# Unread TensorE products ahead of 23 steps of a small vision model

**Trace summary.** How to read it: one execution, slowest core, us unless ns; L and a number is a source line. 1 busy time by engine, 2 the same in 40 slices (tenths; PEclk the granted TensorE clock), 3 DMA queues, 4 the chain that set the end, 5 groups by cost and what they waited for, 6 DMA issues and landing times.

```text
span 224.1 us, 2981 instructions
## 1 busy us (share of the span) xinstructions
PE 189.6 (85%) x936; PEld 105.4 (47%) x937; DVE 123.4 (55%) x320; ACT 111.2 (50%) x249; POOL 72.7 (32%) x155
## 2 busy tenths in 40 slices
PE   0699997999999999927588999999999947728964
PEld 0366654666545565412353655655555422314343
DVE  0021241269397978587536676475066788753651
ACT  0031252615365458333642567867653587464671
POOL 1015231778702052100121023456223376254200
PEclk9999999999999999997555999999999995575785
DMA  6999999960000079700000000000000000000001
GB/s 159 226 208 211 231 216 361 402 288 7 0 1 0 0 274 423 288 0 0 0 0 0 1 3 1 0 0 3 0 0 0 3 1 0 0 0 0 0 23 40
DMA packets 10473, 18.91 MB, mean 84 GB/s; under 512 B 850, under 2 KB 8154, under 8 KB 9690
## 3 DMA queue, kind: packets, MB, share of 16 engines
q1 hardware_dynamic: 9540, 17.93, 27.4%
q10 hardware_dynamic: 918, 0.79, 1.4%
HBM read 18.39 MB, written 0.33 MB: 84 GB/s over the span
## 4 chain that ended last, share of the span: by engine, by line
PE 66%; DMA 9%; ACT 8%; SPq 7%; DVE 5%; issue 3%; POOL 2%; DVEq 0%; POOLq 0%; ACTq 0%
PE bank L405 57%; DMA x_sb<-in_xk 9%; SPq L364 5%; PE bank L410 4%; PE bank L694 1%; SPq L372 1%; PE bank L628 1%; DVE prod L1177 1%; ACT prod L963 1%; ACT kvb L843 1%; ACT pe L859 1%; PE bank L588 1%; POOL y_sb L1037 1%; SPq L368 1%; ACT yT_sb L730 1%
## 5 line engine op out<-in xcount | busy, mean ns | idle before, releaser
L405 PE MATMUL bank<-cw_sb,x_sb 120*64 120x256 f32 x360 | 44.7, 406 | 8.8 <-DMA x_sb<-in_xk 8.8
L405 PEld LDWEIGHTS bank<-cw_sb,x_sb 120*64 120x64 f32 x360 | 28.2, 146 | 23.8 <-issue 8.9
L1008 POOL TENSOR_SCALAR veps<-mv 128x1 f32<-128x1 f32 (+1 forms) x35 | 9.5, 272 | 77.2 <-DVE mv L1108 77.1
L405 PE MATMUL bank<-tw,lnT 128*128 128x512 f32 x72 | 34.0, 597 | 0.0
L730 ACT ACTIVATE pe<-bank 128x256 f32<-128x256 f32 (+1 forms) x27 | 9.9, 370 | 31.2 <-PE bank L405 25.9
L405 PE MATMUL bank<-gu_sb,pe 128*128 128x512 f32 (+1 forms) x80 | 24.6, 496 | 0.0
L1009 POOL TENSOR_TENSOR rstd<-veps,nhalf 128x1 f32<-128x1 f32 (+1 forms) x35 | 21.8, 623 | 2.9
L1107 DVE BATCH_NORM_STATS2 stats<-pe 128x6 f32<-128x256 f32 x18 | 7.6, 420 | 24.8 <-ACT pe L730 24.6
L730 ACT ACTIVATE kvb<-bank 128x512 f32<-128x512 f32 (+1 forms) x23 | 13.2, 575 | 14.0 <-PE bank L405 12.6
L410 PE MATMUL bank<-cst_sb,pe 128*128 128x128 f32 (+1 forms) x60 | 12.5, 292 | 7.4 <-ACT pe L796 6.5
L405 PEld LDWEIGHTS bank<-tw,lnT 128*128 128x128 f32 x72 | 12.6, 190 | 10.4 <-issue 9.8
(11 more groups left out here) (204 smaller groups left out, 319.0 us busy)
## 6 DMA issues: line engine op xcount, KB each, us to landing
x_sb<-in_xk SPq DMA_DIRECT2D x4, 600.0 KB, 11.9
gu_sb<-in_moe_gu SPq DMA_DIRECT2D x2, 1024.0 KB, 17.1
x_sb<-in_xk SPq DMA_DIRECT2D x2, 900.0 KB, 18.0
x_sb<-in_moe_d SPq DMA_DIRECT2D x1, 1280.0 KB, 9.0
tw<-in_tokw SPq DMA_DIRECT2D x2, 512.0 KB, 15.5
tw<-in_tokw SPq DMA_DIRECT2D x1, 1024.0 KB, 17.1
x_sb<-in_ffg SPq DMA_DIRECT2D x1, 1024.0 KB, 4.9
x_sb<-in_ffu SPq DMA_DIRECT2D x1, 1024.0 KB, 11.0
```

The source lines that it names most:

```text
L405: return te.matmul(o, l, r, start=(c == 0), stop=(c == n - 1))
L1008: link(po.tensor_scalar(veps[0:r, i:i + 1], mv[0:r, i, 1:2], EPS, None, ALU.add))
```

**Old kernel.**

| what | before |
|---|---|
| median of 3 runs | 224.5 us (222.39 to 224.74) |
| the profiled execution, its own time | 225.99 us |
| its span | 224.1 us |
| mean granted TensorE clock | 0.891 |
| TensorE busy | 189.6 us (85%) |
| VectorE busy | 123.4 us (55%) |
| ScalarE busy | 111.2 us (50%) |
| share of TensorE in the chain that ended last | 66% |

**Reference program.**

```python
h = tokenizer(x)      # 14x14 patches; LayerNorm, q/kv, softmax over 9 patches, projection,
                      # a class token with attention over the grid, and a last product (mod)
h = h + attn0(layernorm(h))   # 16 heads over 5 tokens, quantized weights
h = h + moe(layernorm(h))     # 8 experts, top 2, and one shared expert
h = h + attn1(layernorm(h))   # 16 heads, rotary positions
h = h + ffn(layernorm(h))     # 256 -> 1024 -> 256, quantized activations and ternary weights
return h
```

**Change tried.**

`claim` issues, for 23 of the steps, a given number of products of `ones` with `ones` into the bank that it has just claimed, before the waits for the step's operands. The step's own first product starts the bank anew, so nothing reads them. In two steps the claim moves ahead of a wait for operands, and TensorE waits for the constants before its first step.

```diff
+WARM = {
+    ("xT0", 0): 14, ("qkv0", 0): 2, ("qkv0", 2): 2, ("aggT", 1): 8, ("proj", 1): 10, ("loT", 1): 2,
+    ("mod", 1): 3, ("lnloT", 1): 1, ("ao0", 0): 2, ("xT1", 2): 10, ("qkv1", 4): 2, ("xTq", 0): 1, ("xTq", 1): 3,
+    ("fg", 0): 2, ("fg", 1): 3, ("fg", 4): 2, ("yT1", 1): 4, ("yT1", 2): 19, ("ao1", 1): 2, ("ao1", 2): 2,
+    ("fd", 0): 1, ("fd", 1): 3, ("fT", 3): 5,
+}
 ...
             def claim(kind, i):
                 b = bank_of(kind, i)
                 if TURN[kind, i]:
                     te.wait_ge(free[b], TURN[kind, i])
+                for _ in range(WARM.get((kind, i), 0)):
+                    te.matmul(bank[b][:, 0:P], ones[:, :], ones[:, :], start=True, stop=True)
                 return b
 ...
             def ff_up(k):
                 j, half = k // 2, k % 2
-                read("xTq", j)
-                te.wait_ge(intB, 3)
                 for kind, wq in (("fg", gateq), ("fu", upq)):
                     b = claim(kind, k)
+                    if kind == "fg":
+                        read("xTq", j)
+                        te.wait_ge(intB, 3)
 ...
             def ff_down(j):
                 r = ROWS[j]
+                b = claim("fd", j)
                 read("fT", 2 * j)
-                b = claim("fd", j)
 ...
+            te.wait_ge(consts_ready, 7)
             for kind, i in TENSOR_ORDER:
                 run[kind](i)
```

**After the run.** Change in run time: -4.1%.

The changed kernel takes 214.56 us (median of 4 runs, 214.07 to 215.59) against 224.62 us (4 runs, 222.39 to 225.85): the ratio is 0.959, with a 95% interval of 0.951 to 0.967. The profiled execution has a span of 212.4 us and a mean granted clock of 0.999, against 224.1 us and 0.891. Medians are over all runs, while ratios and intervals leave out every run that lies over 1.5% above the fastest of its kernel. The profiled executions took 225.99 us before and 214.3 us after, so the traces differ by 11.7 us where the medians differ by 10.1.

What follows compares the result with a forecast made beforehand. TensorE, on the chain of waits at half clock, was taken to bound the affected parts. Full clock would save 16.7 us; about 55%, 9 us, off 224.5 gave 215.5 us, range 209.5 to 221.5.

Steps and rivals of the forecast that it cites:

- 55% of 16.7 us: Share expected of the gain from half-clock TensorE work: 10.7 us in five stretches, up to 6 us more elsewhere; 9 us off.
- three losses: Reasons for expecting only 55%: clock returns late, VectorE and ScalarE become the next wait, some unread products overhang; not sized singly.
- part of every stretch passes before the clock is back: In TensorE's half-clock stretches, full clock returns only after part of each has passed; no size of its own.
- VectorE and ScalarE become the next wait in the attention stages: In the attention stages, these engines limit what faster TensorE work can save; no size of its own.
- some products overhang their gap: Some unread products outlast the idle gap they fill in TensorE's queue; no size of its own within the 55%.
- an unread product takes 0.13 us at full clock and 0.26 us at half: Cost of each added 128-column product on TensorE, from a like-for-like pair; 103 products add 13 to 27 us, mostly into idle time.
- The slower case: Clock stays at half and unread products with short waits delay real ones by 3 to 4 us, to 228 us; slower 0.06.

**Why the prediction was right.**

The main cause is TensorE's granted clock. Before, it was 0.50 in most of the time from 107 to 124, 186 to 195, 199 to 209 and 216 to 222 us, where TensorE was for the most part on the chain of waits; with the 103 unread products the mean clock is 0.999, and the kernel takes 214.56 us instead of 224.62. With the products left out and the moved claims kept, the kernel took 226.22 us, at a clock of 0.890 in its trace, so the products did it. With only the 44 products up to attention 0, that stage shrank from 17.68 to 11.92 us, and with only the 59 behind it the final part (attention 1 and the last layer) shrank from 44.22 to 39.15 us, each as with all of them: 10.8 us in these traces. The first gain is steady: the three traces with the clock lost there and no 8-column products have 17.46 to 17.68 us, and the four in which it held have 11.92 to 12.15. The second is not: without any unread product in it the final part took 44.22, 44.38 and 42.20 us in three traces. With all 103 products at 8 columns instead of 128 the clock was lost again (0.890) and the kernel took 234.81 us, so their mere presence in the queue is not what wins the time. In each of the eight traces, cut into stretches of 1 us, the clock is 0.50 or 1.00, with a value between them only in the one stretch in which it changes. In that of before (length, TensorE busy, clock, DMA share, GB/s):

```profile
107.00:108.00 1.00, 0.17 (x1) 0.58 0.00 0
108.00:109.00 1.00, 1.00 (x3) 0.50 0.00 0
...
123.00:124.00 1.00, 1.00 (x6) 0.50 0.00 0
124.00:125.00 1.00, 1.00 (x7) 0.88 0.00 0
125.00:126.00 1.00, 1.00 (x6) 1.00 0.00 0
```

- Forecast: 9 us off, to 215.5 us. Measured 10.1 us between the medians, and a ratio of 0.959 (0.951 to 0.967). The size was right, and in part by luck. The forecast took 55% of 16.7 us, half of the TensorE work that it saw at half clock. The 55% was a guess for three losses, the next three points, and the first of them did not occur. Taken over the work counted in each part, it gives 3.5 us for attention 0 and 5.7 us for the rest, where the traces show 5.76 and 5.07. The 16.7 us also counted two stretches with clocks of 0.58 and 0.54 as slow throughout.
- Forecast: part of every stretch passes before the clock is back. This step failed: with the products the clock was never lost before TensorE's last product ended at 209.56 us (1.00 in every stretch of 1 us up to 211 us, mean 0.999), and in attention 0 more was won than it allowed. The gain there was 5.76 us of 17.68, where the TensorE pieces on the chain of before from 107.83 to 125 us add up to 14.9 us and half of that is 7.5. What the forecast took this term from, that the clock falls behind idle time and comes back only behind unbroken work, is more than the trace of before shows (length, TensorE busy, clock, DMA share, GB/s):

```profile
98.00:99.00 1.00, 0.00 (x0) 1.00 0.00 0
...
100.00:101.00 1.00, 0.89 (x4) 0.67 0.00 0
101.00:102.00 1.00, 1.00 (x6) 0.50 0.00 0
...
195.00:196.00 1.00, 0.41 (x1) 0.54 0.00 0
196.00:197.00 1.00, 0.00 (x0) 1.00 0.00 0
```

  Through a wait of 3.97 us, from 95.17 to 99.14 us, the clock read 1.00, and it fell between 100 and 101 us, with TensorE busy. It was back at 196 us, in the midst of the wait of 4.50 us, with TensorE idle since 195.41 us. What sets the moment of a fall or a rise was not shown.
- Forecast: VectorE and ScalarE become the next wait in the attention stages. This held in part: GpSimd was in it too, with the longest share. In the chain of before, the work from 110.5 to 113.8 us was TensorE's, by way of one eviction. In the chain of after (start us, us, what) the same place is a LayerNorm, passed between three engines:

```profile
106.96 1.12 PE bank L413 x4
...
108.10 0.44 DVE lo L1203
...
108.56 0.44 DVE stats L1119
...
109.02 0.20 DVE mv L1120
...
109.28 0.23 POOL veps L1020
...
109.59 0.63 POOL rstd L1021
...
110.31 0.40 POOL shift L1024
...
110.80 0.61 ACT xh L808
...
111.45 0.44 PE bank L418 x2
```

  From 108.10 to 111.45 us, 3.35 us, the chain holds nothing of TensorE: 1.26 us of it are GpSimd's, 1.08 VectorE's and 0.61 ScalarE's. By the chains this piece, from the start of the projection to the transposes at 111.45 us, takes 4.49 us against 5.93 before. Half of its TensorE work before would have been 2.4 us, so about 1 us of the 1.7 us that attention 0 fell short of 7.5 is lost here. The rest was not followed.
- Forecast: some products overhang their gap. This held, in at least two places on the chain of after. The four products ahead of the second tile's transposes in attention 1 took 1.16 us (8 instructions at 183.45 us), and three in the last layer took 0.94 us (6 instructions at 195.70 us), though neither step had a wait left to fill. That is 2.1 us. With only the five large groups kept (8 to 19 products each, 61 in all), the final part took 39.02 us, no longer than with all, although its clock was at 0.50 for over three microseconds. No run removed these seven alone, so what they are worth net of the clock that they help to keep was not tried.
- Forecast: an unread product takes 0.13 us at full clock and 0.26 us at half. This was the term mis-sized. A row of the profile counts instructions, and the "four products" read from x4 were two: the kernel's loop for the projection has two. Measured: 19 products (38 instructions) in 4.40 us at full clock, 0.23 us each. Three of them (6 instructions) took 0.94 us at full clock, 0.31 us each, and 1.65 us at half, 0.55 us each, the latter in the run that kept only the 18 small groups (1 to 5 products each, 42 in all). With 8 columns each, 19 took 8.11 us at half clock, 0.43 us each. The forecast of the time survived because most waits were long enough at full clock, and because its sum had no number for this cost beside the 55%.
- The slower case, that the clock stays at half and every unread product costs double, was named at 228 us. It doesn't happen with all 103 at 128 columns. It does with 8: the same count, the same places, a clock of 0.890 and 234.81 us. The price was underrated in part for the same reason, the two instructions of each product.

What stays open: whether a given wait loses the clock. The same unfilled wait of 2.46 us lost it in the kernel before, without any unread products and with the 59 of the final part alone, and kept it with the 42 of the small groups alone. The four runs of that last kernel have mean clocks of 0.944 to 0.953, against 0.884 to 0.899 for the seven of the kernel before beside them, so one lucky execution is unlikely; why it held is not shown. The small groups' own worth in the whole is open too. With the 61 products of the large groups the kernel took 217.81 us, 3.3 us above the whole change by medians taken at different times. Its trace, of the fastest run, shows both stages as short as the whole's, and its head is 1.8 us longer, a difference that is there before the first unread product. Its four times rise as their mean clocks fall (0.992 at 216.15 us, 0.953 at 219.19 us), so part of the 3.3 us is probably clock that the small groups would have kept; this is argued and not tested.

**What to carry to other kernels.**

Read the granted clock by stretch before anything else where TensorE is on the chain of waits but idles between steps: the projection took 2.04 us at 0.50 and 1.10 us at 1.00, so by estimate from this pair a stretch at 0.50 is worth up to nearly half of its TensorE pieces, less what the next engine's chain puts in their place. Fill the long waits first, with products no longer in sum than the wait at full clock, as the 19 that took 4.40 us of 4.50, and check the clock in the trace: the 19 products of 8 columns did not hold it and took 8.11 us at 0.50, and the kernel with all 103 of that kind was 6% slower than the one before (ratio 1.061). Look also for products whose step has no wait left: here they stood on the chain at their full price, 1.16 and 0.94 us. Before the duration of one product is read from a row, set the row's count beside the kernel's loop: here two products were x4 and two transposes x2.

**What the runs showed of the hardware.**

- A product of 8 columns on a 128x128 f32 weight takes nearly the time of one of 128 at full clock: 0.115 us an instruction (2.29 us for 20) against 0.120 (2.40 us for 20). At half clock the gap is larger: the same six instructions took 1.45 us with 8 columns and 1.65 us with 128. The weights, 128x128, are the same in both. Whether their load is what bounds the thin one was not isolated.
- The clock fell from 1.00 to 0.51 within 98 to 99 us while the record had TensorE busy for all of that microsecond and the one before (1.00 of 1.00 us in both), with products of 8 columns. With products of 128 columns in the same place, the 14 that took 3.39 us, it stayed at 1.00.
- The kernel before varies from 219.3 to 229.2 us over seven runs, the changed one from 214.07 to 215.59 over four. The mean granted clock goes with it roughly: 0.921 at 219.3 us, 0.907 at 222.0, 0.900 at 224.23, and 0.885 at 229.2. In the traces a lower mean is more time at half clock: about 49 us of that of before (mean 0.891), and 0.4 us of that of after (0.999), where TensorE had already ended. What makes one execution lose it for longer than the next is not shown. The slowest run of the changed kernel is below the fastest of the kernel before.
